# A four-layer graph network: the edge sort by source carries node rows instead of records, and the attribute sum moves beside the mean

**Profile.** One profiled execution on the slowest core, in us unless ns is written; L12 is line 12 of the kernel. 1 busy time (PEld: TensorE's weight loads), 2 busy tenths in 40 slices (PEclk: granted clock), 3 DMA queues, 4 the chain that ended last, 5 costly groups with the idle time before them and its releaser, 6 DMA issues.

```text
span 9080.2 us, 77595 instructions
## 1 busy us (share of the span) xinstructions
PE 4809.8 (53%) x16496; PEld 3553.6 (39%) x16496; DVE 5823.1 (64%) x19149; ACT 740.6 (8%) x1970; POOL 6638.2 (73%) x6544
## 2 busy tenths in 40 slices
PE   0466015555555565555666666677774444454444
PEld 0355013333433343433433334455553444443333
DVE  8677028888666656666688888777776444454444
ACT  0000000000000000000133333111111000010000
POOL 5777777777677767777677774777774777757776
PEclk9766558888777777777777677555555555565555
DMA  2344011111211121111221212322222222222222
GB/s 46 69 99 110 5 16 52 52 52 52 60 53 53 53 61 53 53 53 53 58 48 48 48 48 46 81 77 75 75 72 60 53 53 53 53 66 53 53 53 62
DMA packets 405854, 517.26 MB, mean 57 GB/s; under 512 B 137378, under 2 KB 304102, under 8 KB 405126
## 3 DMA queue, kind: packets, MB, share of 16 engines
q0 software_dynamic: 208736, 381.82, 17.9%
q1 hardware_dynamic: 193626, 129.06, 4.8%
q10 hardware_dynamic: 3020, 1.36, 0.1%
HBM read 476.00 MB, written 38.09 MB: 57 GB/s over the span
## 4 chain that ended last, share of the span: by engine, by line
POOL 60%; issue 19%; PE 9%; DMA 6%; DVE 6%; ACT 0%; DVEq 0%; POOLq 0%; SPq 0%
POOL RING L1837 34%; POOL REC L1786 9%; POOL RING L1851 9%; PE PS L1317 7%; POOL RING L1860 6%; DMA RING<-TAB,IDX 5%; POOL RC L1860 3%; DVE RC L540 1%; DVE RING L433 0%; PE PS L1362 0%; PE PS L1510 0%; PE PS L1411 0%; DMA RING<-TABG,IDX 0%; DVE ST L700 0%; DVE RC L390 0%
## 5 line engine op out<-in xcount | busy, mean ns | idle before, releaser
L1837 POOL DMA_INDIRECT RING<-TAB,IDX x2418 | 2315.5, 958 | 806.1 <-issue 679.9
L1317 PE MATMUL PS<-RB,RING 128*128 128x256 f32 x4836 | 1729.0, 521 | 1338.6 <-DMA RING<-TAB,IDX 1292.1
L1317 PEld LDWEIGHTS PS<-RB,RING 128*128 128x128 f32 x4836 | 1201.0, 260 | 1865.7 <-issue 1246.9
L685 DVE TENSOR_TENSOR RA<-RA,PS 128x256 f32 x2418 | 996.2, 412 | 877.1 <-PE PS L1317 823.7
L685 DVE TENSOR_TENSOR RB<-RB,PS 128x128 f32 x2490 | 714.3, 287 | 1180.6 <-PE PS L1317 1159.2
L1317 PE MATMUL PS<-OH,RING 128*128 128x128 f32 x3324 | 812.5, 424 | 916.2 <-DMA RING<-TABM,IDX 404.8
L1786 POOL DMA_INDIRECT REC<-RC x800 | 959.9, 1200 | 301.3 <-issue 242.6
L671 DVE TENSOR_SCALAR RB<-IOTA,KEY,WE 128x256 f32<-128x256 f32 x2418 | 1077.6, 446 | 105.7 <-ACT RA L1631 46.8
L1317 PEld LDWEIGHTS PS<-OH,RING 128*128 128x128 f32 x3324 | 709.3, 316 | 1017.3 <-issue 781.3
L1851 POOL DMA_INDIRECT RING<-TABQ,IDX x806 | 894.0, 1109 | 279.1 <-issue 243.2
L1837 POOL DMA_INDIRECT RING<-TABN,IDX x830 | 784.0, 945 | 350.9 <-issue 252.6
(11 more groups left out here) (380 smaller groups left out, 6163.7 us busy)
## 6 DMA issues: line engine op xcount, KB each, us to landing
RING<-in_edge_attr_dram SPq DMA_DIRECT2D x830, 64.0 KB
RING<-TAB,IDX POOLq DMA_INDIRECT x2418, 2.5
RA<-KRD SPq DMA_DIRECT2D x52, 512.0 KB
RING<-TABN,IDX POOLq DMA_INDIRECT x830, 2.5
RING<-TABM,IDX POOLq DMA_INDIRECT x830, 2.5
RING<-TABQ,IDX POOLq DMA_INDIRECT x806, 2.6
REC<-RC POOLq DMA_INDIRECT x800, 2.6
TAB<-HN SPq DMA_DIRECT2D x18, 512.0 KB, 3.2
```

Source lines behind the costliest of these rows:

```text
L685: v.tensor_tensor(sl, sl, sums_of(k, weighted), ALU.add).then_inc(s_ad, 1)
L1317: m = t_.matmul(sums_of(t, wide), GD[:, slot_, :], one_hot(t, wide), start=True, stop=True)
L1837: p.indirect_dma_start(GD[:, t % SLOTS, :], None, table, bass.IndirectOffsetOnAxis(ap=idx[:, t:t + 1], axis=0)).then_inc(s_ring[t // 4 % 1 ...
```

**Timings so far.**

- median of 3 runs: 9085.56 us (9081.25 to 9087.84)
- profiled execution: 9082.01 us, span 9080.2 us
- GpSimd (POOL) busy: 6638.2 us, 73% of the span
- VectorE (DVE) busy: 5823.1 us, 64%
- TensorE matmul (PE) busy: 4809.8 us, 53%
- chain that ended last: POOL 60%, issue 19%, PE 9%, DMA 6%, DVE 6%
- granted TensorE clock, mean: 0.659 of full speed

**Reference program.**

```python
h = jnp.maximum(_layernorm(x), 0.0)
# layer 0: heads = src, tails = dst
def _wgc_layer(h, W, rel_w, heads, rels, tails):
    msg = rel_w[rels][:, None] * h[tails]
    agg = jax.ops.segment_sum(msg, heads, num_segments=N_ENT) + h
    return jnp.tanh(agg @ W)
# three such layers (W1, W2, W3), then a softmax over all edges and one more sum by src
# layer 1: graph attention, sums by dst
# layer 2:
msg = x_nei[src] + edge_attr @ w_edge_W.T
out = jax.ops.segment_sum(msg, dst, num_segments=n)
out = jax.nn.relu(x @ w_self_W.T + w_self_b + out / deg)
# layer 3: one of two linear maps of X[src], by edge type, summed by dst
```

**Change tried.** The ranks by `src` are now found tile by tile from the order by `dst`, with one-hots of 25 windows and two matmuls for every 16 tiles. TensorE looks up the normed rows by a turned one-hot of `dst`, ScalarE writes them out weighted by the relation, and GpSimd scatters whole rows of 132 numbers (128 features, key, `dst`, weight) to their places by `src` in DRAM (`ROWD`). The first sum then reads `ROWD` in order with plain DMAs of four tiles, and VectorE copies key, index and weight of the other passes out of the rows. The 800 record scatters and the 806 gathers from `TAB0` go. The attribute sum goes from the time of the scatter into the mean pass, as a second matmul and a second add for each tile; the attribute weights are applied after it, in `neighbours`, instead of in the own term.

```diff
-            for c in range(SC_FIRST, EC):
-                scatter(c)
+            for w in range(NW):
+                p.indirect_dma_start(ROWD, bass.IndirectOffsetOnAxis(ap=PADP[:, w:w + 1], axis=0), PADROW, None).then_inc(s_padput, 16)
+            for t in range(NTL):
+                if t % 16 == 0:
+                    p.wait_ge(s_pos, t // 16 + 1)
+                if t % 4 == 0:
+                    p.wait_ge(s_ev, t // 4 + 1)
+                p.indirect_dma_start(ROWD, bass.IndirectOffsetOnAxis(ap=POSI[:, t:t + 1], axis=0), STG[:, t % 16, :],
+                                     None).then_inc(s_put[t // 4 % 4], 16)
...
-            for layer in range(3):
+            for layer in range(1, 3):
                 p.wait_ge(s_tab[layer], 16 * 7)
                 gathers(SUM0 + layer, TAB[layer], IDX0)
...
+            def pos_a(c):
+                v.tensor_tensor(OHWIN, IOTA[:, 0:NW].unsqueeze(2).to_broadcast([128, NW, 16]),
+                                WINK[:, 16 * c:16 * c + 16].unsqueeze(1).to_broadcast([128, NW, 16]),
+                                ALU.is_equal).then_inc(s_ohw, 1)
+
+            def pos_b(c):
+                v.wait_ge(s_pre, c + 1)
+                v.tensor_copy(RX[:, :, 1:17], PS[5][:, 0:NW * 16].rearrange("p (w s) -> p w s", s=16)).then_inc(rank.sem, rank.one())
+                v.tensor_copy(RX[:, :, 0], RS_[:, :, 16] if c else PADB).then_inc(rank.sem, rank.one())
+                own_done(rank)
+                v.tensor_tensor_scan(RS_.rearrange("p w s -> p (w s)"), RMASK.rearrange("p w s -> p (w s)"),
+                                     RX.rearrange("p w s -> p (w s)"), 0.0, ALU.mult, ALU.add).then_inc(rank.sem, rank.one())
...
+            for c in range(NC1):
+                for j in range(4):
+                    turned_keys(4 * c + j)
+                    for t in range(16 * c + 4 * j, 16 * c + 4 * j + 4):
+                        wsel(t)
+                    if j == 1 and c + 1 < NC1:
+                        pos_a(c + 1)
+                if c + 1 < NC1:
+                    pos_b(c + 1)
...
+                for q in range(4 * c, 4 * c + 4):
+                    t_.wait_ge(s_tn, q + 1)
+                    if q >= 3:
+                        t_.wait_ge(s_ev, q - 2)
+                    for t in range(4 * q, 4 * q + 4):
+                        w = window(t_, regs, WTAB1, t, ND)
+                        m = t_.matmul(PS[q % 3][:, t % 4 * 128:t % 4 * 128 + 128], TQ[:, q % 4, t % 4 * 128:t % 4 * 128 + 128],
+                                      HN[:, bass.ds(w, 1), 0:128].rearrange("p a b -> p (a b)"), start=True, stop=True)
+                    m.then_inc(s_lk, 1)
+                    if q % 4 == 1 and c + 1 < NC1:
+                        ranks(c + 1)
...
+                    if q >= 4:
+                        a_.wait_ge(s_put[q % 4], 64 * (q // 4))
+                    for t in range(4 * q, 4 * q + n):
+                        a_.activation(STG[:, t % 16, 0:128], PS[q % 3][:, t % 4 * 128:t % 4 * 128 + 128], ACT.Copy, scale=EXT[:, t, 2:3])
+                    a_.activation(STG[:, 4 * q % 16:4 * q % 16 + n, 128:131], EXT[:, 4 * q:4 * q + n, :], ACT.Copy).then_inc(s_ev, 1)
...
+            for q in range(-(-NT0 // 4)):
+                if q >= 8:
+                    s_.wait_ge(s_mm, q - 7)
+                n, s = min(4, NT0 - 4 * q), 4 * q % SLOTS0
+                s_.dma_start(RG0[:, s:s + n, :], ROWD[512 * q:512 * q + 128 * n, :].rearrange("(a p) d -> p a d", p=128)).then_inc(
+                    s_quad[q % 8], 16)
...
+            def row_ends(t):
+
+                n, s = min(4, NT0 - t), t % SLOTS0
+                landed(v, SUM0, t)
+                v.tensor_copy(KEY0[:, t:t + n], RG0[:, s:s + n, 128]).then_inc(s_ext, 1)
+                v.tensor_copy(IDX0[:, t:t + n], RG0[:, s:s + n, 129]).then_inc(s_ext, 1)
+                v.tensor_copy(WE0[:, t:t + n], RG0[:, s:s + n, 130]).then_inc(s_ext, 1)
...
+                        if also is not None:
+                            sl = also[:, bass.ds(w * width, width)]
+                            v.tensor_tensor(sl, sl, attr_sums(k), ALU.add)
...
+                    if attr:
+                        t_.matmul(attr_sums(t), AROWS[:, t % 16, :], one_hot(t, wide), start=True, stop=True)
...
+                        t_.matmul(o, AG[:, k * 128:(k + 1) * 128], WTR[1], start=True, stop=False)
+                        m = t_.matmul(o, ATC[:, k * 128:(k + 1) * 128], WTR[2], start=False, stop=True)
```

More of the change, by code:

```diff
@@ L325, in program @@
         ATTR, SUM0, SCORES, GAT, MEAN, TYPED = 0, 1, 4, 5, 6, 7
[L326 to L329, removed]
+        ROW_PASSES = (0, NT0, NT0, NT0, NT0, NL1, NTL, NTL)
+        seen = [None, None, [0] * 12]
+        for n_ in ROW_PASSES[2:]:
+            seen.append([seen[-1][s] + sum(min(4, n_ - 4 * q) for q in range(s, -(-n_ // 4), 12)) for s in range(12)])
         before, fours_before = {}, {}
-        for k_ in (ATTR, SUM0, SUM0 + 1, SUM0 + 2, MEAN, TYPED):
+        for k_ in (SUM0, SUM0 + 1, SUM0 + 2, MEAN, TYPED):
             fours_before[k_] = sum(-(-ROW_PASSES[i] // 4) for i in before)
@@ L411, in place @@
                 v.wait_ge(c.sem, c.n)
-                v.tensor_scalar(tmp, tmp, 128.0 if padded else 1.0, -1.0, ALU.mult, ALU.add).then_inc(c.sem, c.one())
+                v.tensor_scalar(tmp, tmp, 1.0, -1.0, ALU.mult, ALU.add).then_inc(c.sem, c.one())
                 v.wait_ge(c.sem, c.n)
                 v.tensor_tensor(offs, tmp, PS[0][:, 0:nb], ALU.add).then_inc(c.sem, c.one())
[L415 to L424, removed]
+                for b in range(nb):
+                    m = msk[b % 2].bitcast(I32)
@@ L425, in place @@
                     v.wait_ge(c.sem, c.n)
[L426 to L429, removed]
+                    v.tensor_scalar(m, key, float(b), None, ALU.is_equal).then_inc(c.sem, c.one())
                     v.wait_ge(c.sem, c.n)
-                    v.tensor_scalar(m, key[:, cut:EC], float(b), None, ALU.is_equal).then_inc(c.sem, c.one())
+                    v.tensor_tensor_scan(scn, work2[0:EP, :], m, offs[0:EP, b:b + 1], ALU.mult, ALU.add).then_inc(c.sem, c.one())
@@ L447, in _ @@
[L447 to L460, removed]
@@ L590, in decode @@
                 v.wait_ge(prep.sem, prep.n)
[L592 to L597 removed]
+            bn, bt, bu, bw, bv = (ST[:, 32 * k:32 * k + NW] for k in range(5))
+            v.tensor_scalar(wi, slot(0), 8, None, ALU.arith_shift_right).then_inc(prep.sem, prep.one())
@@ new lines, in _ @@
+            own_done(prep)
+            v.tensor_copy(wk, wi).then_inc(prep.sem, prep.one())
+            v.memset(bn, 0.0).then_inc(prep.sem, prep.one())
+            v.tensor_copy(LANE, tf[:, 0:1]).then_inc(prep.sem, prep.one())
+            v.tensor_scalar(LANED, tf[:, 0:1], float(DUMP), None, ALU.add).then_inc(prep.sem, prep.one())
+            for b in range(NW):
+                v.wait_ge(prep.sem, prep.n)
+                v.tensor_scalar(rs(1 + b % 2), wk, float(b), None, ALU.is_equal, ALU.add,
+                                accum_out=bn[0:EP, b:b + 1]).then_inc(prep.sem, prep.one())
@@ new lines, in _ @@
+            prep.at["windows"] = prep.n
+            v.wait_ge(s_prep_t, 3)
+            v.tensor_copy(bt, PS[1][:, 0:NW]).then_inc(prep.sem, prep.one())
+            wt = SI[:, 8:8 + NW]
+            own_done(prep)
+            v.tensor_scalar(wt, bt, 127.0, None, ALU.add).then_inc(prep.sem, prep.one())
+            own_done(prep)
+            v.tensor_scalar(wt, wt, 7, None, ALU.arith_shift_right).then_inc(prep.sem, prep.one())
+            own_done(prep)
+            v.tensor_copy(bu, wt).then_inc(prep.sem, prep.one())
@@ new lines, in _ @@
+            own_done(prep)
+            v.tensor_tensor_scan(CUM0[:, :], ONES[:, 0:NW], bu, 0.0, ALU.mult, ALU.add).then_inc(prep.sem, prep.one())
+            own_done(prep)
+            v.tensor_tensor(PADB, CUM0[:, :], bu, ALU.subtract).then_inc(prep.sem, prep.one())
+            own_done(prep)
+            v.tensor_scalar(PADB, PADB, 128.0, None, ALU.mult).then_inc(prep.sem, prep.one())
+            own_done(prep)
+            v.tensor_tensor(bt, bt, PADB, ALU.add).then_inc(prep.sem, prep.one())
@@ new lines, in _ @@
+            v.tensor_scalar(bw, CUM0[:, :], 128.0, None, ALU.mult).then_inc(prep.sem, prep.one())
+            own_done(prep)
+            v.tensor_scalar(bt, bt, LANE, None, ALU.add).then_inc(prep.sem, prep.one())
+            own_done(prep)
+            v.tensor_tensor(bw, bt, bw, ALU.is_lt).then_inc(prep.sem, prep.one())
+            v.tensor_scalar(bv, IOTA[:, 0:NW], 128.0, LANED, ALU.mult, ALU.add).then_inc(prep.sem, prep.one())
+            own_done(prep)
+            v.tensor_tensor(bt, bt, bv, ALU.subtract).then_inc(prep.sem, prep.one())
@@ new lines, in _, with stats @@
+            own_done(prep)
+            v.tensor_tensor(bt, bt, bw, ALU.mult).then_inc(prep.sem, prep.one())
+            own_done(prep)
+            v.tensor_tensor(PADP, bt, bv, ALU.add).then_inc(prep.sem, prep.one("padp"))
```

(199 more changed lines are left out.)

535 lines of the change are left out of this document (263 added, 272 removed).

**Forecast.** Up to the first sum's end, GpSimd's indirect DMAs were taken to bound the kernel; one train of 830 row scatters and a sum at VectorE's pace replace them. 9085 - 100 + 15 = 9000 us, range 8880 to 9140.

**Effect.** Faster: a run takes 4.7% less time than it did.

| | before | after |
|---|---|---|
| median | 9086.7 us (8 runs) | 8655.61 us (8 runs, 8649.09 to 8661.57) |
| profiled execution, span | 9080.2 us | 8647.5 us |
| GpSimd busy | 6638.2 us | 5751.8 us |
| VectorE busy | 5823.1 us | 5748.0 us |
| TensorE matmul busy | 4809.8 us | 4931.0 us |

The ratio is 0.9526, 95% interval 0.9515 to 0.9536: 431 us faster, where 86 us were forecast.

The account below looks back on a forecast made before the run.

Parts of the forecast that it names:

- the cost of a row scatter: Scatter train on GpSimd: a scatter of 132-number rows should cost 1.58 us, so 830 end at about 1466 us.
- the pace of the first sum: First sum: at VectorE's pace, about 0.95 us a tile, 766 us for 806, ending near 2240 us, some 100 us earlier.
- The first row scatter: Start of the kernel: first row scatter estimated at 155 us, after VectorE's counts, decoding and first lookup, 25 pad scatters before it.
- The attribute sum: Mean pass, which now takes the attributes: stays bound by GpSimd's gathers at 1.29 us a tile, other engines under 1070 us.
- TensorE's matmul time there: Mean pass: TensorE's 507 us roughly double, still under 1070 us, so the gathers remain the bound.
- The 15 us set aside for the work behind the mean pass: After the mean pass: the extra weight matmuls cost about 15 us.
- work that stands in line behind a GpSimd train: First sum: work that ran beneath a GpSimd train now follows one, so the gain is small, some 100 us.

**Why the prediction was wrong.**

The direction was right and the size was not: 9000 us were forecast, 8655.61 us came, below the lower bound of 8880 us.

**The main cause of the gain.** The first sum no longer waits for one GpSimd gather a tile and runs at the pace of VectorE, which also has less to do in it: from its first matmul to its last add it took 1034.9 us before and 651.4 us after. With the read-back of the records, which is gone too, the stretch from the end of the scatter to the second sum fell from 1073.7 to 675.0 us: 399 of the 433 us by which the profiled spans differ. Two parts of the change meet there. First, the rows of the first sum come from plain loads of an ordered table. With gathers put back into the changed kernel, and nothing else altered, it took 9023.74 us, 368 us more. Second, VectorE has less to do in the pass, since the choice of each tile's weight and the multiplication went under the scatter, where VectorE was busy for only 639 of 1095 us. With plain loads alone, put into the kernel before, it took 8896.67 us, 189 us less than before; there VectorE still chose the weights and took over as the limit, and the sum took 849.5 us. So the plain loads take GpSimd's limit of 1.28 us a tile away, and VectorE's work decides how far the sum can then fall: to 1.05 us a tile with the old work, to 0.81 us with the lighter one. The two gains can't be added from single changes: undoing the feeding costs 368 us when VectorE is light, and doing it alone gives 189 us when VectorE is not. That VectorE is the new limit was shown by building each one-hot twice: 201 us more. That the lighter work, and nothing else of the change, made the step from 1.05 to 0.81 us is read from the traces; no run put the choice of the weights alone back.

**First step that failed: the cost of a row scatter.** It was put at 1.58 us with its gap, the price of the old record scatter and the dearer of two models; the other was a gather of 132-number rows at 1.46 us. It took 1.31 us: 830 of them ran from 163.0 to 1250.1 us, 1087 us instead of 1311. This is 224 us of the 344 us of error, the largest term. Both models carried costs that have nothing to do with a row's length. The record scatter had 125 rows, a row scatter has 128: in one run that put both into GpSimd's idle time, forms of 125 rows took 1.18 to 1.19 us and forms of 128 rows 0.95 to 0.98 us, at 4 as at 528 bytes. That is 0.2 of the 0.27 us; the rest is a shorter gap, 0.32 us against 0.38. The Trainium skill, page "DMA: Bandwidth & Descriptors", section "Why a DMA increments its semaphore by 16 and not by 1", says that a DMA is spread over the largest number of engines, up to 16, that divides the outermost length (above one) of both its sides, some direct copies excepted. By that rule, as an estimate, 125 rows would go to 5 engines and 128 to 16. The runs show only GpSimd's own time, 0.2 us more for 125 rows; which engines moved them, no run here shows. The 132-number gather, that of the pass which computes the scores, was lengthened beside VectorE: one took 1.64 us beside a 1.21 us bf16 instruction of VectorE, where its neighbours took 0.94 us, and all 163 gathers that began with more than 0.2 us of such an instruction to go took longer by what was left of it, less 0.11 to 0.13 us. The Trainium skill, page "SBUF — State Buffer", section "Who interferes with whom", says that a VectorE instruction with two inputs in SBUF contends with a GpSimd instruction that reads SBUF. The trace agrees for this one, which compares two tiles in SBUF beside gathers that read their indices there; no run here took the VectorE instruction away. The warning stood in the profile of the kernel before: the 830 gathers of the mean pass, 512 bytes and 128 rows, took 0.945 us each, and neither model had been checked against them for what else differed.

**Second step that failed: the pace of the first sum.** It was put at 0.95 us a tile, from 0.45 us for a one-hot, 0.41 us for an add and the copies of the row ends. It ran at 0.81 us, and from the scatter's end to the sum's end 658 us passed instead of 774, 116 us of the error. Three things were missed. The 0.45 us was that of a one-hot with the weight multiplied in; without it a one-hot took 0.35 us, and the change had moved the weight into the scattered rows. In the records an add starts before the one-hot ahead of it has ended, so one-hot plus add took 0.71 us where their durations sum to 0.77 us. And the copies of the row ends, for which the forecast left some 0.09 us a tile, took 0.03. Against these, VectorE stopped 47 times for up to 0.9 us, 42.5 us in all, for a reason that the trace doesn't show.

**What held.** The first row scatter was forecast at 155 us and came at 163 us, with the 25 scatters of padding before it; the 155 us was an estimate with no sum behind it, so the closeness is in part luck. The attribute sum moved at almost no price: from the first gather of the mean pass to the first of the typed pass, 1113.4 us before and 1117.5 us after. TensorE's matmul time there did not double, as was said, but rose from 506.5 to 659.6 us (windows of 1070 and 1080 us) with 80% more instructions (2025 and 3647): the granted clock of the stretch rose from 0.52 to 0.77, so more of it ran at 2.4 and less at 1.2 GHz. The 15 us set aside for the work behind the mean pass were too many; everything after the first sum differs by 3 us.

**The reasoning as a whole.** The forecast saw the right places, and explained a small gain by work that stands in line behind a GpSimd train now. It does stand there; but the train is shorter than its models said, and the work in line is much quicker than a GpSimd train. Both errors made the forecast too slow, so neither hid the other.

**What to carry to other kernels.**

Where a pass is fed by one indirect DMA a tile, look for a pass before it that already touches the rows: scattered once into order, they can be read by plain loads at the pace of the next engine, here VectorE with 0.81 instead of 1.28 us a tile. Then look at what that engine still has to do in the pass: with the old VectorE work it was 1.05 us. Before a duration is borrowed from another instruction, ask what else differs: rows (125 or 128), what ran beside it, whether a factor is folded in. And count a chain of instructions from start to start, not by their durations.

**What the runs showed of the hardware.**

An indirect DMA cost GpSimd 0.95 to 0.98 us for 128 rows and 1.18 to 1.19 us for 125, with no visible effect of 4 or 528 bytes and nearly none of the direction (48 of each of eight forms). A bf16 instruction of VectorE that reads two tiles in SBUF stretched a gather that began with more than 0.2 us of it to go by what was left, less 0.11 to 0.13 us (163 of 163 gathers; 0.94 to 1.64 us in the one shown). The f32 one-hots and adds, which read one tile in SBUF each, left gathers at 0.95 us: 256 wide in the first sum with gathers put back (0.955 us), 128 wide in the mean pass (0.945 us).
